# Two convolution products that share their weights in one 384-column matmul, with the halves joined afterwards

## The edit

The products of the high weights with the high and the low half of `y` become one matmul of 384 columns into both halves of a PSUM area of 384 columns; the product of the low weights goes into its first half, as before. ScalarE scales the second half into `conv`. VectorE scales the first half and adds it to `conv`, and in a second operation applies the relu and adds the residual. These two stand in VectorE's program one slot later, between the addition of the bias and the masking. GpSimd no longer adds; its statistics follow one slot later and stand behind its subtraction `sig_low`.

```diff
--- before.py
+++ after.py
@@ -793,6 +793,7 @@
                 s_conv = sem("s2_conv")
                 s_relu = sem("s2_relu")
                 s_x2 = sem("s2_x2")
+                s_cmb = sem("s2_combined")
                 s_stat = sem("s2_stat")
                 s_sst = sem("s2_stat_store")
                 s_lrpad = sem("s2_lrpad")
@@ -868,12 +869,6 @@
                             wait(pool, s_sigh, 8 * b + j + 1)
                             nc.gpsimd.tensor_tensor(sig[:, j % 2, 1], z[:, :, :], sig[:, j % 2, 0], ALU.subtract).then_inc(s_sigl, 1)
 
-                        def add(b, j):
-                            wait(pool, s_relu, 8 * b + j + 1)
-                            wait(pool, s_xres[j % 2], 64 * b + 16 * (j // 2) + 16)
-                            wait(pool, s_st[j % 2], 64 * b + 16 * (j // 2))
-                            nc.gpsimd.tensor_tensor(x2t[:, j % 2], conv[:, :], xres[:, j % 2], ALU.add).then_inc(s_x2, 1)
-
                         def stats(b, j):
                             wait(pool, s_x2, 8 * b + j + 1)
                             stat_ops(pool, s_stat, STAT * b, j, (s_sst, 16 * b))
@@ -882,11 +877,11 @@
                             if not last:
                                 sig_low(b + (j + 1) // NT, (j + 1) % NT)
                             if not first:
-                                add(b - (j == 0), (j - 1) % NT)
-                                stats(b - (j == 0), (j - 1) % NT)
+                                if not (isinstance(b, int) and b == 0 and j < 2):
+                                    stats(b - (j < 2), (j - 2) % NT)
 
                         batches(pool, slot, lambda: sig_low(0, 0))
-                        add(B - 1, NT - 1)
+                        stats(B - 1, NT - 2)
 
                     @block.vector
                     def _(dve):
@@ -937,9 +932,24 @@
                             nc.vector.tensor_scalar(oscale[:, j % 2:j % 2 + 1], rden[:, j % 2:j % 2 + 1], fac[:, 3:4], None,
                                                     ALU.mult).then_inc(s_osc, 1)
 
+                        def combine(b, j):
+                            n = 8 * b + j
+                            wait(dve, s_relu, n + 1)
+                            nc.vector.scalar_tensor_tensor(conv[:, :], p_d[:, j % 2, 0:C], oscale[:, j % 2:j % 2 + 1], conv[:, :],
+                                                           ALU.mult, ALU.add).then_inc(s_cmb, 1)
+                            wait(dve, s_cmb, n + 1)
+                            wait(dve, s_xres[j % 2], 64 * b + 16 * (j // 2) + 16)
+                            wait(dve, s_st[j % 2], 64 * b + 16 * (j // 2))
+                            if not (isinstance(b, int) and b == 0 and j < 2):
+                                wait(dve, s_stat, STAT * (b - (j < 2)) + stat_at[(j - 2) % NT] + 1)
+                            nc.vector.scalar_tensor_tensor(x2t[:, j % 2], conv[:, :], 0.0, xres[:, j % 2],
+                                                           ALU.max, ALU.add).then_inc(s_x2, 1)
+
                         def slot(b, j, first, last):
                             if not last:
                                 add_bs(b + (j + 1) // NT, (j + 1) % NT)
+                            if not (isinstance(b, int) and b == 0 and j < 2):
+                                combine(b - (j < 2), (j - 2) % NT)
                             if not first:
                                 mask(b - (j == 0), (j - 1) % NT)
                             row_max(b, j)
@@ -947,7 +957,9 @@
 
                         nc.vector.memset(lr[:, :, :], 0.0).then_inc(s_lrpad, 1)
                         batches(dve, slot, lambda: add_bs(0, 0))
+                        combine(B - 1, NT - 2)
                         mask(B - 1, NT - 1)
+                        combine(B - 1, NT - 1)
 
                     @block.scalar
                     def _(act):
@@ -984,7 +996,7 @@
                             wait(act, s_conv, n + 1)
                             wait(act, s_osc, n + 1)
                             wait(act, s_x2, n)
-                            nc.scalar.activation(conv[:, :], p_d[:, j % 2, 0:C], ACT.Relu,
+                            nc.scalar.activation(conv[:, :], p_d[:, j % 2, C:2 * C], ACT.Copy,
                                                  scale=oscale[:, j % 2:j % 2 + 1]).then_inc(s_relu, 1)
 
                         def slot(b, j, first, last):
@@ -1051,7 +1063,7 @@
                             n = 8 * b + j
                             if not by_k:
                                 wait(pe, s_pkl, 3 * n + 3)
-                            wait(pe, s_relu, n - 1)
+                            wait(pe, s_cmb, n - 1)
 
                             order = [(t, k) for k in range(K) for t in range(NT)] if by_k else [(t, k) for t in range(NT) for k in range(K)]
                             for t, k in order:
@@ -1059,10 +1071,10 @@
                                     wait(pe, s_pkl, 3 * n + k + 1)
                                 if j == 0 and k == 0:
                                     wait(pe, s_y[t], 16 * b + 16)
-                                for w, m in ((0, 0), (0, 1), (1, 0)):
-                                    last = nc.tensor.matmul(p_d[:, j % 2, 0:C], pkx[:, w, k, t], yx[:, t, m, k * C:(k + 1) * C],
-                                                            start=(t == 0 and k == 0 and w == 0 and m == 0),
-                                                            stop=(t == NT - 1 and k == K - 1 and w == 1))
+                                nc.tensor.matmul(p_d[:, j % 2, 0:2 * C], pkx[:, 0, k, t], yx[:, t, :, k * C:(k + 1) * C],
+                                                 start=(t == 0 and k == 0), stop=False)
+                                last = nc.tensor.matmul(p_d[:, j % 2, 0:C], pkx[:, 1, k, t], yx[:, t, 0, k * C:(k + 1) * C],
+                                                        start=False, stop=(t == NT - 1 and k == K - 1))
                             last.then_inc(s_conv, 1)
 
                         def slot(b, j, first, last):
```

## What the kernel has to compute

```python
S = jnp.einsum('nm,bmv->bnv', Vs, jax.nn.sigmoid(prod_s + bs))
S = jax.nn.softmax(S, axis=1)
rhs_c = jnp.einsum('kij,bij,bift->kbjft', cheb, S, x_tat)      # K = 3, N = 1024
out = jax.nn.relu(jnp.einsum('kbjft,kfo->bjot', rhs_c, Theta))
x = x + out          # then a feed-forward layer on the normalised x
```

## Where the time went without the edit

| what | value |
|---|---|
| time, median of 3 runs (lowest to highest) | 3096.34 us (3094.05 to 3101.74) |
| the profiled execution: its own time / its span | 3099.79 us / 3098.1 us |
| mean granted TensorE clock, share of 2.4 GHz | 0.979 |
| busy share of the span: TensorE, VectorE, ScalarE, GpSimd | 95%, 63%, 43%, 30% |
| L1036 logits, 6144 matmuls, busy | 1352.5 us |
| L1063 convolution, 9216 matmuls, busy; idle before them | 783.6 us; 4.3 us |
| L919 low halves on VectorE, 384, busy; idle before them | 594.3 us; 71.8 us (for ScalarE's high halves) |
| L925 row maximum on VectorE, 128, idle before them | 184.1 us (for the logits) |

### Profiler output for the unedited kernel

How to read it: one execution, slowest core, us unless ns; L and a number is a source line. 1 busy time by engine, 2 the same in 40 slices (tenths; PEclk the granted TensorE clock), 3 DMA queues, 4 the chain that set the end, 5 groups by cost and what they waited for, 6 DMA issues and landing times. The chain is left out here.

```text
span 3098.1 us, 58662 instructions
## 1 busy us (share of the span) xinstructions
PE 2934.8 (95%) x22216; PEld 1983.1 (64%) x22216; DVE 1963.7 (63%) x2687; ACT 1316.9 (43%) x1660; POOL 941.3 (30%) x959
## 2 busy tenths in 40 slices
PE   5899979999999999999999999999999999977999
PEld 4566645666666676666667666667666666654665
DVE  3777765666656666656666665666665666659652
ACT  3666644444444444444434444444444444423221
POOL 2233212232232323222323323232322232323553
PEclk9899989999999999999999999999999999988999
DMA  6444432121221212121212122121212121214331
GB/s 240 176 144 150 151 132 75 41 75 50 69 72 53 72 41 81 41 72 49 73 41 71 50 71 72 53 72 41 81 41 72 50 72 41 74 52 125 105 109 53
DMA packets 169252, 247.91 MB, mean 80 GB/s; under 512 B 18566, under 2 KB 114950, under 8 KB 168654
## 3 DMA queue, kind: packets, MB, share of 16 engines
q1 hardware_dynamic: 166286, 223.27, 22.6%
q0 software_dynamic: 2752, 21.34, 1.8%
HBM read 175.35 MB, written 69.21 MB: 79 GB/s over the span
## 5 line engine op out<-in xcount | busy, mean ns | idle before, releaser
L1036 PE MATMUL p_b<-vt_split,sig 128*128 128x512 f16 x6144 | 1352.5, 380 | 4.4 <-POOL sig L869 4.4
L1036 PEld LDWEIGHTS p_b<-vt_split,sig 128*128 128x128 f16 x6144 | 602.7, 98 | 704.9 <-issue 7.2
L1063 PEld LDWEIGHTS p_d<-y_split,p_split 128*128 128x128 f16 x9216 | 766.0, 98 | 35.2 <-issue 4.3
L1063 PE MATMUL p_d<-y_split,p_split 128*128 128x192 f16 x9216 | 783.6, 246 | 4.3 <-DVE p_split L919 4.3
L919 DVE TENSOR_TENSOR p_split<-p_k,p_split 128x1024 f16<-128x1024 f32 x384 | 594.3, 1573 | 71.8 <-ACT p_split L972 71.8
L909 DVE SCALAR_TENSOR_TENSOR p_k<-cheb,fac,p_c 128x1024 f32<-128x1024 f32 x384 | 478.5, 1274 | 8.8 <-PE p_c L1046 8.8
L875 POOL TENSOR_TENSOR hold<-conv,x_res 128x192 f32<-128x192 f32 x128 | 76.1, 595 | 1234.8 <-ACT conv L987 1234.8
L979 ACT ACTIVATE e_t<-p_b,nmx,fac 128x1024 f32<-128x1024 f32 x128 | 154.2, 1205 | 692.5 <-DVE nmx L928 692.5
L899 DVE SCALAR_TENSOR_TENSOR z<-p_a,fac,bs_tile 128x512 f32<-128x512 f32 x256 | 180.4, 746 | 405.6 <-PE p_a L1024 400.1
L972 ACT ACTIVATE p_split<-p_k 128x1024 f16<-128x1024 f32 x384 | 390.1, 1047 | 25.3 <-DVE p_k L909 8.8
L869 POOL TENSOR_TENSOR sig<-z,sig 128x1024 f16<-128x1024 f32 x128 | 284.7, 2224 | 371.7 <-ACT sig L966 369.4
(11 more groups left out here) (195 smaller groups left out, 2225.4 us busy)
## 6 DMA issues: line engine op xcount, KB each, us to landing
bs_tile<-in_bs SPq DMA_DIRECT2D x128, 512.0 KB, 3.6
y_scratch<-yt SPq DMA_DIRECT2D x128, 288.0 KB, 2.1
y_split<-y_scratch SPq DMA_DIRECT2D x128, 288.0 KB, 4.8
xf<-in_x SPq DMA_DIRECT2D x16, 768.0 KB, 5.0
cheb<-in_cheb POOLq DMA_DIRECT2D x3, 4096.0 KB, 23.4
x_res<-in_x SPq DMA_DIRECT2D x128, 96.0 KB, 2.0
x_scratch<-hold SPq DMA_DIRECT2D x128, 96.0 KB, 1.6
x<-x_scratch SPq DMA_DIRECT2D x64, 192.0 KB, 3.0
```

The costliest lines, as they stand in the source:

```text
L1036: last = nc.tensor.matmul(p_b[:, 512 * c:512 * c + 512], sig[:, j % 2, w, t], vt[:, m, t, 512 * c:512 * c + 512], start=(t == 0 and w == 0 ...
L1063: last = nc.tensor.matmul(p_d[:, j % 2, 0:C], pkx[:, w, k, t], yx[:, t, m, k * C:(k + 1) * C], start=(t == 0 and k == 0 and w == 0 and m = ...
```

## Expected

TensorE was taken to set the pace in the spatial stage. Per slot, 0.25 us of new wait less 0.06 us saved, times 128, gave about +24 us: 3119 us predicted, range 3087 to 3147.

## On the chip

About level: a run takes 0.26% more time than it did.

The changed kernel takes 3106.75 us (median of 11 runs, 3103.99 to 3113.02); the kernel before, in the same rounds, 3098.09 us. The ratio is 1.0026, interval 1.0016 to 1.0037: 8.7 us slower. The forecast had the side right and the size too large; by its own bins this is "within 0.3%", which it gave a chance of 0.25.

The account below looks back on a forecast made before the run.

Parts of the forecast that it names:

- within 0.3%: Whole-kernel time bin: the change leaves the time within 0.3% of before, chance 0.25; slower by over 0.3% had 0.65.
- VectorE's two new operations: Ahead of the masking in each slot: two 192-column operations, 0.37 us each, with gaps 0.8 us of the 1.12 us slack.
- GpSimd between the two last low halves: In nearly every slot, a GpSimd operation gets between VectorE's last two low-half subtractions, adding about 0.5 us to the pair.
- A new wait of 0.25 us per slot: TensorE before the convolution: 0.8 + 0.5 - 1.12 is about 0.2 us of new wait, 0.25 us with a short handover.
- Fewer matmuls: TensorE's convolution: 48 matmuls instead of 72, about 2.5 ns saved each, 0.06 us per slot, at most 8 us in 128 slots.
- The other side: GpSimd's statistics stay out from between the two subtractions, slack just holds, fewer matmuls bring about 3089 us; no separate chance.

## Looking back

### Why the prediction was right in direction and wrong in size

It forecast 24 us slower: 32 us of new waits (0.25 us in each of 128 slots) less 8 us saved by fewer matmuls. (On the 3096 us of the time before that makes 3120; it wrote 3119.) It came out at 8.7 us slower. The main cause of the slowdown is the wait that was forecast: the convolution waits for VectorE's last low halves. With GpSimd's statistics moved ahead of its subtraction, and nothing else, the changed kernel takes 3080.04 us instead of 3106.75, so the wait costs 26.7 us; without it the change is 18 us faster than the kernel before.

- **VectorE's two new operations, 0.8 us**: right, 0.82 us in the trace. They use up most of the 1.12 us between the last low half and the convolution, and alone they cost nothing: the kernel at 3080.04 us has them too.
- **GpSimd between the two last low halves, about 0.5 us in nearly every slot**: right in kind, 0.3 to 0.5 us in size; the pair took 3.75 to 3.91 us in 125 of 128 slots, most often 3.84, where 3.44 was usual before. Alone this costs nothing either: the kernel before with its statistics moved behind the subtraction had the pair at 3.84 us and took 3098.65 us. The Trainium skill, page "SBUF — State Buffer", section "SBUF: two separate sides", says that VectorE and GpSimd share a port pair by an exclusive lock, and that the loser waits for the whole instruction. The trace agrees on both sides: a GpSimd statistic took 1.57 us instead of 0.59 while VectorE's subtraction ran, and VectorE's pair grew by 0.40 us.
- **A new wait of 0.25 us per slot**: the two parts are 0.82 + 0.40 us against 1.12 us of slack, 0.10 us too much, and the convolution of the slot looked at starts 0.16 us later than before. Ordinary slots are 17.75 us in the mean, 0.18 us above the 17.57 us of the kernel without the collision. Two slots of each batch lose more: the one with the turn of the loop 0.48 us and the one behind it 0.40 us. All in all 26.7 us against the 32 forecast.
- **Fewer matmuls, at most 8 us**: this is the step that failed. The saving was worked out per slot as 24 matmuls x 2.5 ns = 0.06 us, and that is what a slot shows (17.62 against 17.57 us). The Trainium skill, page "TensorE: Matmul & The Clock Gate", section "Wait — 56ns, not 53.3ns?", gives about 2.5 ns per matmul beside the columns at 2.4 GHz; the trace agrees, with 82.5 ns for 192 columns and 5.88 us for the 48 matmuls. But "at most" was wrong, because the turns of the loop were put at nothing. The stage is a loop with one turn per batch, and at each turn TensorE stood idle for about 2.2 us, 28.3 us in 13 turns. With 48 matmuls per convolution it was 21.0 us in the changed kernel and 17.6 us in the one without the collision; with 71 it was 28.2 and 29.8 us. And behind the turn the granted clock fell in some batches (0.86 over the logits at 1613.53 us before, 1.00 in the changed kernel behind a turn). With the collision taken away, going from 71 to 48 matmuls took the kernel from 3099.16 to 3080.04 us: 17.5 to 19 us (each against the kernel before in its own rounds, or as they stand), not 8.
- **The other side, 3089 us if the statistics did not meet the low halves**: with the statistics kept away from them the kernel took 3080 us, faster still than forecast, because the saving was sized too small in that sum too.

So the wait was sized somewhat too large, by 5 us, and the saving at less than half of what it is, by 10 us; the two errors add up to the 15 us between the forecast and the measurement. The terms do not simply add, however. With the collision left in place, the same matmuls are worth 29.5 us (3136.25 us with 71, 3106.75 with 48), and with 71 matmuls the collision costs 37 us (3136.25 against 3099.16). That kernel with 71 matmuls and the collision had ten of 13 slots behind a turn at 18.9 us or longer, the one without the collision one of 13. So the saving is more than twice the forecast either way, but whether the wait was too large or too small in the forecast depends on which kernel it is taken from.

What a turn does is settled in part. The profile shows one 16 KB packet of instructions at each of the 13 turns, in all six kernels: it starts 2.5 to 3.0 us before TensorE's next matmul and has landed 1.5 to 1.7 us before it, with 71 or 72 matmuls as with 48. (The packets of this queue are 189 in the executions with 71 or 72 matmuls and 159 with 48, so it follows TensorE's program.) What differs is how long TensorE still works after the packet's start: 0.4 to 0.5 us in the mean with 71 or 72 matmuls, 1.1 to 1.2 us with 48. So the idle time is shorter because more of the same stretch is covered by work. The Trainium skill, page "Runtime: NRT & Kernel Launch", section "Instruction fetch mechanics", says that a taken branch whose target lies outside the instructions held has to have them fetched first. The packets agree with that; that TensorE waits for them is not shown, since the profile names no releaser. Still open are why more work is left behind the packet's start with fewer matmuls, why a turn takes less again without the collision at the same number of matmuls (17.6 against 21.0 us), and why the clock fell behind ten turns in one kernel and behind one in another.

### What to carry to other kernels

Two engines that are both off the critical path can put each other on it: count the slack of the slower one against its new work and against the collision that the new order brings, as a sum, because here each part alone cost nothing and both together 26.7 us (0.82 + 0.40 us against 1.12 us of slack). When a change takes instructions away from the engine that sets the pace, look at the loop's turns too and not at the slot alone. And when work moves to a later slot, place it where the engine that shares its port isn't about to finish something that others wait for: two calls exchanged turned a 0.26% loss into a gain of 0.6%.

### What the runs showed of the hardware

A GpSimd operation that waits behind a VectorE operation with two SBUF operands gets in before the next such VectorE operation, though that one was ready: the pair of low halves grew from 3.44 to 3.84 us with one statistic in between, and that statistic took 1.57 us instead of 0.59. Masking operations with one operand in PSUM ran at 1273 to 1274 ns in all these kernels.

TensorE's idle time at the turn of a loop depends on what the loop holds: 2.2 to 2.3 us per turn with 71 or 72 matmuls per convolution, 1.4 to 1.6 us with 48. In each turn one 16 KB packet of instructions lands 1.5 to 1.7 us before the next matmul, in all six kernels.

The difference reaches beyond the idle itself. Where a turn had left TensorE idle for 2.5 us, the granted clock behind it was down to 0.86 over a 12.07 us stretch in one case and to 0.58 over 2.26 us in another, parts of it at the lower level of 1.2 GHz; behind a turn of 1.77 us it stayed at 1.00. The idle time does not decide it alone: of two turns in the kernel before, the slot behind 1.98 us of idle took 19.06 us and the one behind 2.42 us took 17.62.
